# Transposed probabilities of an attention unit: the second of the two PSUM tiles copied by ACT, the first by DVE

### Which function is being tuned?

```python
def attention(x, ctx, Wq, Wk, Wv, Wo, bo):
    q = (x @ Wq).reshape(b, n, HEADS, D_HEAD)
    k = (ctx @ Wk).reshape(b, m, HEADS, D_HEAD)
    v = (ctx @ Wv).reshape(b, m, HEADS, D_HEAD)
    sim = jnp.einsum('bihd,bjhd->bhij', q, k) * SCALE
    attn = jax.nn.softmax(sim, axis=-1)
    out = jnp.einsum('bhij,bjhd->bihd', attn, v).reshape(b, n, HEADS * D_HEAD)
    return out @ Wo + bo
```

### What was edited?

In the five phases with 16 heads, quad 2j+1 is copied from psT to PT by ACT, as one activation with the function Copy, and no longer by DVE. In units 0 to 2 of a group with projections ACT does this behind the exponentials of the next unit; in units 1 and 2 also behind a copy of a projection (drain_q, drain_k), in unit 0 ahead of one. In unit 3 it follows the copy of the first half of the values. Quad 2j stays with DVE. ACT's existing helper, which served only L1, now picks the PSUM tile by phase.

```diff
 # ACT, attention(ph, g, left), for j in range(UNITS):
                     if j + 1 < UNITS:
                         exps(ph, g, 2 * j + 3, psS[1])
                     if proj and j == 0:
+                        drain_turned(ph, g, 1)
                         drain_q(proj[0], 1, ub + 2)
                     if proj and j == 1:
                         drain_q(proj[0], 2, ub + 4)
+                        drain_turned(ph, g, 3)
                     if proj and j == 2:
                         drain_k(3, ub + 7)
+                        drain_turned(ph, g, 5)
+                    if not proj or j == 3:
+                        drain_turned(ph, g, 2 * j + 1)
...
 # ACT, drain_turned(ph, g, i):
                 act.wait_ge(t_full, quads_before(ph, g) + i + 1)
-                act.activation(PT[:, i % 2, :], psT[0][:, :], ACT.Copy).then_inc(pt_ready, 1)
+                act.activation(PT[:, i % 2, :], psT[0 if KIND[ph] == L1 else 1][:, :], ACT.Copy).then_inc(pt_ready, 1)
...
 # DVE, attention(ph, g, left):
                     norms(2 * j)
-                    drain_turned(ph, g, 2 * j + 1)
                     if j + 1 < UNITS:
                         reciprocals(ph, g, 2 * j + 3)
```

### What did one profiled run look like?

How to read it: one execution, slowest core, us unless ns; L and a number is a source line. 1 busy time by engine, 2 the same in 40 slices (tenths; PEclk the granted TensorE clock), 3 DMA queues, 4 the chain that set the end, 5 groups by cost and what they waited for, 6 DMA issues and landing times. The chain is left out here.

```text
span 2185.5 us, 49266 instructions
## 1 busy us (share of the span) xinstructions
PE 2068.7 (95%) x17632; PEld 1853.5 (85%) x17632; DVE 1395.3 (64%) x3636; ACT 1135.7 (52%) x4102; POOL 612.2 (28%) x577
## 2 busy tenths in 40 slices
PE   6999999999989999999978999999999999998899
PEld 5888888888879977787867888888988888887899
DVE  5766677767756632444467767776666776767665
ACT  4555565555544434535345556565555665555443
POOL 2322243323244400101022323242323332323343
PEclk9999999999999999999998999999999999999999
DMA  4300001000030020000002000002000020000000
GB/s 138 83 0 0 0 6 68 6 10 5 1 113 27 1 78 7 9 5 10 6 10 83 11 7 7 1 3 82 0 0 1 6 69 5 10 5 1 6 14 20
DMA packets 37107, 49.93 MB, mean 23 GB/s; under 512 B 10369, under 2 KB 31873, under 8 KB 35713
## 3 DMA queue, kind: packets, MB, share of 16 engines
q1 hardware_dynamic: 36562, 47.20, 7.0%
q10 hardware_dynamic: 432, 1.21, 0.2%
HBM read 46.31 MB, written 2.10 MB: 22 GB/s over the span
## 5 line engine op out<-in xcount | busy, mean ns | idle before, releaser
L504 POOL TENSOR_TENSOR Pr<-Pr,rsum 128x512 f32<-128x512 f32 x352 | 366.2, 1045 | 1336.0 <-DVE rsum L949 1336.0
L603 ACT ACTIVATE Pr<-psS,negmax 128x128 f32<-128x128 f32 x1376 | 489.4, 379 | 224.7 <-DVE negmax L940 224.6
L1256 PE MATMUL psG<-hTh,WAh 128*128 128x256 f32 x1088 | 333.1, 306 | 8.2 <-DVE hTl L908 4.2
L1258 PE MATMUL psG<-hTh,WAl 128*128 128x256 f32 x1088 | 310.1, 285 | 0.0
L1257 PE MATMUL psG<-hTl,WAh 128*128 128x256 f32 x1088 | 310.0, 285 | 0.0
L940 DVE TENSOR_REDUCE negmax<-psS 128x4 f32<-128x512 f32 x344 | 225.3, 685 | 121.9 <-PE psS L1342 87.6
L603 ACT ACTIVATION_READ_ACCUMULATOR Pr<-psS,negmax 128x1 f32 x1376 | 299.4, 218 | 0.0
L954 DVE COPY PT<-psT 128x512 f32<-128x512 f32 x320 | 220.7, 690 | 110.4 <-PE psT L1294 110.4
L1256 PE MATMUL psO<-WBh,Oh 128*128 128x256 f32 x896 | 263.0, 294 | 0.0
L1258 PE MATMUL psO<-WBh,Ol 128*128 128x256 f32 x896 | 255.3, 285 | 0.0
L1257 PE MATMUL psO<-WBl,Oh 128*128 128x256 f32 x896 | 255.2, 285 | 0.0
(11 more groups left out here) (185 smaller groups left out, 4708.6 us busy)
## 6 DMA issues: line engine op xcount, KB each, us to landing
cRaw<-in_ctx SPq DMA_DIRECT2D x32, 192.0 KB, 2.4
raw<-in_L_xattn_Wq SPq DMA_DIRECT2D x3, 1024.0 KB, 4.9
raw<-in_L_xattn_Wo SPq DMA_DIRECT2D x3, 1024.0 KB, 12.7
raw<-in_L_xattn_a_Wq SPq DMA_DIRECT2D x2, 1024.0 KB, 5.6
raw<-in_L_xattn_a_Wo SPq DMA_DIRECT2D x2, 1024.0 KB, 14.2
cRaw<-in_ctx SPq DMA_DIRECT2D x32, 64.0 KB, 2.1
raw<-in_L_xattn_ff_Wp SPq DMA_DIRECT2D x1, 2048.0 KB, 7.5
raw<-in_L_xattn_Wq SPq DMA_DIRECT2D x1, 2048.0 KB, 7.4
```

Source lines behind the costliest of these rows:

```text
L504: pool.tensor_tensor(p4, p4, rsum[:, i % 4, :].unsqueeze(2).to_broadcast([P, 4, P]), ALU.mult).then_inc(p_ready, 1)
L603: ins = act.activation(Pr[:, i % 4, h * P:(h + 1) * P], scores[:, h * P:(h + 1) * P], ACT.Exp, bias=negmax[:, i % 4, h:h + 1], accum_out=e ...
L1256: pe.matmul(ps, lh, rh, start=start, stop=False)
L1258: return pe.matmul(ps, ll, rh, start=False, stop=stop)
```

### How fast was the old version?

| what | value |
|---|---|
| time, median of 3 runs | 2189.65 us (2188.66 to 2191.76) |
| the profiled execution's own time | 2187.71 us |
| its span | 2185.5 us |
| TensorE matmuls (PE) busy | 2068.7 us, 95% |
| TensorE weight loads (PEld) busy | 1853.5 us, 85% |
| DVE busy | 1395.3 us, 64% |
| ACT busy | 1135.7 us, 52% |
| POOL busy | 612.2 us, 28% |
| copy psT to PT on DVE (L954) | 320 copies, 220.7 us, 690 ns each |
| mean granted TensorE clock | 0.985 of full speed |

### What was predicted before the run?

The prediction took TensorE, busy 95% of the span, to bound the kernel, so only its stops counted. Terms of -23, +16 and +4 us summed to -3 us, giving 2187 us, with a range of 2177 to 2199 us.

### Faster or slower?

About level: a run takes 0.26% more time than it did.

The changed kernel takes 2197.25 us (median of 18 runs, 2192.82 to 2201.3), the kernel before, run beside it, 2191.18 us (18 runs, 2186.99 to 2194.16). The ratio is 1.0026, with a 95% interval of 1.0018 to 1.0034: slower by 0.26%, 6.1 us. The time lies inside the forecast range, but the likeliest case was 3 us faster.

A forecast was written before the change was run, and what follows sets the result against it.

The forecast's parts named there:

- the likeliest case: Whole kernel: gain and losses sum to -3 us, giving a predicted time of 2187 us.
- a gain and two losses: First unit -23 us; second and third unit ahead of cross attention +16 us; two groups without a following projection +4 us.
- The first step: First unit: ACT's copy ends before DVE's, held by norm work; about 0.65 us in some 35 of 38 groups, -23 us.
- The second step: Second and third unit: ACT copies a projection first; about 0.35 us lost, 23 cross-attention groups times two, +16 us.
- The third step: Two groups without a following projection: ACT runs eight exponentials ahead of the copy; about 0.65 us in six units, +4 us.
- The closing step: Whole kernel: -23 + 16 + 4 = -3 us, called a near draw of terms six times its size.
- strongest way to end slower: ACT late in self-attention groups too, 30 more units at 0.3 us, and first unit yields half: about 2207 us.

### Why the sum came out on the wrong side

The kernel works in units of four heads, four units to a group. In each unit ACT and DVE copy the transposed probabilities, and TensorE then multiplies them with V; that is the weighing, which cannot start before the copies are there. Most groups also work on pieces of the next group's projections, whose results ACT copies too. The change gave one of the two copies of each unit to ACT. The forecast was 3 us faster, as the sum of a gain and two losses; the kernel became 6.1 us slower.

The main cause: in the second and third unit of the groups that precede a cross attention, ACT reaches the copy of the probabilities only behind a projection's copy, TensorE stops for it, and that loss, 21 to 22 us, takes back nearly all of the 23 us that the first unit gains. The two groups without projections then decide the sign: with ACT's copy behind eight exponentials they cost 5.8 to 10.9 us. Runs that change one part at a time show it:

| part | forecast | part alone, against before | the change against the change without the part |
|---|---|---|---|
| first unit of a group | -23 | 2167.7 - 2191.05 = -23.4 | not run |
| second and third unit | +16 | 2212.62 - 2190.19 = +22.4 | 2197.25 - 2176.3 = +21.0 (ACT's copy put ahead of the projection's) |
| groups without projections | +4 | 2201.1 - 2190.19 = +10.9 | 2197.25 - 2191.41 = +5.8 |
| fourth unit | 0 | 2192.55 - 2190.19 = +2.4, interval holds 0 | not run |
| all | -3 | | 2197.25 - 2191.18 = +6.1 |

The traces add up to the same. Against the mean of two traces of the kernel before, the distances from weighing to weighing in a trace of the changed kernel differ by -20.4 us from a group's fourth unit to the next group's first, by +19.9 us in the second and third unit, and by +5.7 us in, ahead of and behind the groups without projections. In a second trace of the changed kernel it was -20.8, +20.3 and +12.2 us. Gain and loss cancel, and the groups without projections are left.

- The first step, that DVE came late in the first unit since norm steps stood ahead of the copy, and that this was worth some 0.65 us in 35 groups, was right: 23.4 us measured with ACT copying in the first unit alone, and 0.59 to 0.7 us per regular group in the trace. What made it late was DVE's order and not DVE's load: with the copy put ahead of two norm steps on DVE, and nothing moved to ACT, the kernel took 2169.22 us. The Trainium skill, "PSUM — Partial Sum Buffer", section "Engine vs sequencer instructions", says that the queues of ScalarE and VectorE are strictly first in, first out. The traces agree: the copy began 0.60 us behind the projection's copy that stands ahead of it on DVE, and 0.48 us behind it on ACT.

- The second step, the loss in the second and third unit, had the right mechanism and too small a size. The forecast took 0.35 us for both in the 23 groups ahead of a cross attention, 16 us. The trace shows 0.36 us in the second unit (7.36 against 7.00 us from weighing to weighing); in the third it shows 0.47 us in 15 groups (7.44 against 6.97), 0.39 us in five and under 0.05 us in three. Together that is 17.3 us. The forecast also held that ahead of self attention ACT's copy just fits. This held in 12 of 15 groups; in the other three the third unit's weighing came 0.85 us later (8.29 against 7.44 us), 2.5 us in all. The two make 19.9 us, and the 21 to 22 us of the runs agree with that within their intervals. Putting ACT's copy ahead of the projection's, with no instruction more or less, took the kernel to 2176.3 us: the order is the cause, and not ACT's work.

- The third step, +4 us for the two groups without projections at 0.65 us per unit, left out the clock. Per unit at the full clock ACT's place behind eight exponentials costs 0.96 us (6.38 against 5.42 us), not 0.65. But the stops of 2 to 3 us are also where the granted clock falls from 2.4 to 1.2 GHz: sixteen weighing matmuls then take 1.97 us where they take 1.09, and units of 7.9 to 8.2 us appear. With only these two groups' copies on ACT the kernel lost 10.9 us, and the granted clock over the same 22 us of the first of them was 0.77 against 0.92. Whether a fall meets a unit is chance: two groups of one execution of the kernel before took 7.0 and 5.4 us per unit, with equal waits. So this term is not a fixed number. It reads 5.8 us when taken out and 10.9 us when put in alone, and the four parts put in alone add up to +12.3 us and not to +6.1, each with an interval of 2 to 3 us to either side. The Trainium skill, "TensorE: Matmul & The Clock Gate", section "What's actually happening", says that the moment of a change of clock is not tied to the start of the kernel, and so varies from run to run. The traces agree: the first of these groups took 5.42 us per unit in one trace of the kernel before and 7.0 us in the other.

- The closing step called the sum "a near draw of terms six times its size", and that was so. The likeliest case had its sign wrong because two of three terms were taken too small: the loss in the second and third unit by 4 to 6 us, the groups without projections by 2 to 7 us. The forecast's strongest way to end slower, 30 units of self-attention groups that lose too and a first unit that yields half, did not happen; three such units lost.

Neither the freed 114 us of DVE nor the added 79 us of ACT shows in the time: the first unit's gain was the same to 1.5 us with its copy on ACT (2167.7 us) and on DVE (2169.22 us). The version that takes the gain and none of the loss leaves all copies on DVE in a better order (ahead of the norm steps in the first unit, and ahead of other steps in the groups without projections) and took 2164.16 us, 1.1% below the kernel before.

### What carries over to other kernels?

Before work is moved to a less busy engine, read what stands ahead of the late instruction in its own engine's list, and what would stand ahead of it in the other's: here two norm steps and a projection's copy mattered more than 114 us of busy time taken off DVE. Price each unit of a group by itself, from when its input is ready to when its consumer is due, and take the consumer's due time for the shortest variant of the work around it. Where TensorE stops for some microseconds, price the matmuls behind the stop at the lower clock too.

### What was not expected of the hardware?

- The same code in groups that stop TensorE 2.21 us per unit took 5.42 or 7.0 us per unit, by whether the clock had fallen to 1.2 GHz, in one and the same execution.
- A copy of 128x512 on ACT took 0.60 us after an idle stretch and 0.65 us right behind another activation, but the next began 0.48 us after it. On DVE it took 0.69 us and the next began 0.60 us after it.
- The third unit's weighing began 0.13 us after ACT's copy ended (433.91 to 434.04), the second's 0.05 us (426.55 to 426.60). This is the rule in 15 groups ahead of cross attention; in the other eight both distances were 7.36 us. What adds the 0.08 us in the 15 stays open.
